# A last block of four node tiles becomes two of two, and probabilities become the weights of the weighted sums

### What does this kernel compute?

```python
# x (4096, 128); adj (4096, 4096), sparse weights, diagonal present
def gru_cell(x, h):                      # gi = x @ W_ih.T + b_ih, gh = h @ W_hh.T + b_hh
    r = sigmoid(i_r + h_r); z = sigmoid(i_z + h_z)
    n = tanh(i_n + r * h_n)
    return (1 - z) * n + z * h

h = maximum(layernorm(x), 0)
agg = adj @ h
msg = relu(agg @ W_msg.T + b_msg)
x = x + gru_cell(msg, h)                 # 4096 nodes

h = maximum(layernorm(x), 0)
norm2 = norm(h, axis=1, keepdims=True)
cos = beta * (h @ h.T) / (norm2 @ norm2.T + 1e-7)
masked = cos + (1 - adj) * -1e9
x = x + softmax(masked, axis=1) @ h
```

### Which lines change?

- The blocks are (4, 4, 4, 4, 4, 4, 4, 2, 2) tiles. A block of two has 256 columns; one slot then holds two tiles of sources. Every step of the chain of a small block works on half the columns.
- The products of the recurrent weights 4 and 5 with `h` are issued in a step of their own (`h parts`), ahead of the message product.
- The weighted sums use 128-column pieces of the probabilities as stationary weights and 128 columns of values as the moving operand, four pieces times three matmuls per tile. `OUT` comes out with nodes on partitions; the copy of `OUT` and the four turns are gone. The ones of the denominators hold the scale.
- The split is whole for 25 loads rather than 30 beyond the first block; ten more pieces of 1024 columns are split.
- All places in the slot order are new, and the small blocks have two tables of their own.

```diff
+BLOCKS = (4, 4, 4, 4, 4, 4, 4, 2, 2)
-AHEAD = 4
+AHEAD = 3
-WHOLE_LOADS = ((2, 5, 7), (0, 1, 2, 3, 4, 6), (1, 3, 4, 6), (1, 3, 4, 6), (2, 3, 4, 6), (2, 3, 4, 6), (2, 3, 4, 6), (2, 3, 4, 6))
+WHOLE_LOADS = ((4,), (0, 1, 2, 3, 4, 5), (3, 4, 5), (3, 4, 5), (3, 4, 5), (3, 4, 5), (3, 4, 5), (3, 4, 6, 7))
...
 STEP = {
-    "sums taken": 0, "h turned": 0, "msg product": 1, "hT": 0, "msgT": 0, "r, z and hn products": 3, "r, z and hn": 6,
...
+    "sums taken": 0, "h turned": -11, "msg product": 0, "hT": 0, "msgT": 0, "r, z and hn products": 2,
+    "r, z and hn": 10, "in product": 5, "reset part": 5, "kept part": 6, "candidate's argument": 6, "candidate": 10,
+    "gate": 7, "gru turned": 8, "residual": 8, "norms": 16, "invert": 15, "invert again": 15, "normalise": 15,
+    "h1 normalised": 20, "values high": 23, "keys turned": 20, "keys high": 22, "keys low": 20, "values low": 23,
+    "norms kept": 20, "h parts": 2,
+}
+PRE_STEP = {
+    "sums taken": 2, "h turned": -10, "msg product": 2, "hT": -2, "msgT": 7, "r, z and hn products": 5,
...
 LAST_STEP = {
-    "sums taken": 0, "h turned": 0, "msg product": 2, "hT": 0, "msgT": 1, "r, z and hn products": 6, "r, z and hn": 5,
...
+    "sums taken": 4, "h turned": -7, "msg product": 9, "hT": 3, "msgT": 11, "r, z and hn products": 14,
+    "r, z and hn": 16, "in product": 18, "reset part": 13, "kept part": 16, "candidate's argument": 15,
+    "candidate": 29, "gate": 18, "gru turned": 20, "residual": 32, "norms": 35, "invert": 32, "invert again": 32,
+    "normalise": 32, "h1 normalised": 37, "values high": 37, "keys turned": 39, "keys high": 42, "keys low": 46,
+    "values low": 42, "norms kept": 48, "h parts": 13,
 }
-ADD, EXP, SUM, LOW, WEIGH = 1, 2, 5, 3, 7
-SPACING, TAIL_SPACING = 8, 2
+ADD, EXP, SUM, LOW, WEIGH = 1, 5, 7, 6, 10
+SPACING, TAIL_SPACING = 8, 3
...
+            for j in range(first, first + tiles):
+                at = CH * (u % H) + w * (j - first)
+                sums, part = AGG[c % 2][:, 0:w], slice(at, at + w)
...
+        def h_parts(g):
+
+            h = hT[:, g % 2, 0:width(g)]
+            pe.wait_ge(s_hT, g + 1)
+            if g:
+                pe.wait_ge(s_kl, g)
+            else:
+                pe.wait_ge(s_w, 16)
+            product(GC[:, 0:width(g)], 4, h, stop=False)
+            product(GA[:, 0:width(g)], 5, h, stop=False)
...
         def gates(g):
-            product(GC, 4, h, stop=False)
-            product(GC, 1, msgT[:, :], start=False).then_inc(s_rps, 1)
-            product(GB, 6, h)
-            product(GA, 5, h, stop=False)
-            product(GA, 2, msgT[:, :], start=False).then_inc(s_zps, 1)
+            product(GC[:, 0:w], 1, msg, start=False).then_inc(s_rps, 1)
+            product(GB[:, 0:w], 6, hT[:, g % 2, 0:w])
+            product(GA[:, 0:w], 2, msg, start=False).then_inc(s_zps, 1)
...
-        def turn_weighted(weighted, turned):
+        def add_weighted(t, hi, lo):
+
             for r in range(R):
-                if r % 2 == 0:
-                    pe.wait_ge(weighted, r // 2 + 1)
-                last = turn(block_cols(TURNED[r // 2], r % 2), block_cols(weighted_t, r))
-                if r % 2:
-                    last.then_inc(turned, 1)
+                sums, final = block_cols(OUT, r), t == NT - 1
+                nc.tensor.matmul(sums, lhsT=block_cols(hi, r), rhs=vals_hi[:, t, :], start=t == 0 and r == 0, stop=False,
+                                 skip_group_check=True)
+                nc.tensor.matmul(sums, lhsT=block_cols(hi, r), rhs=vals_lo[:, t, :], start=False, stop=False, skip_group_check=True)
+                last = nc.tensor.matmul(sums, lhsT=block_cols(lo, r), rhs=vals_hi[:, t, :], start=False, stop=final,
+                                        skip_group_check=True)
+            return last
...
-            nc.tensor.matmul(OUT, lhsT=vals_hi[:, t, :], rhs=hi, start=t == 0, stop=False)
-            nc.tensor.matmul(OUT, lhsT=vals_hi[:, t, :], rhs=lo, start=False, stop=False)
-            nc.tensor.matmul(OUT, lhsT=vals_lo[:, t, :], rhs=hi, start=False, stop=t == NT - 1).then_inc(s_pv, 1)
+            add_weighted(t, hi, lo).then_inc(s_pv, 1)
...
         pe.wait_ge(s_flag, 1)
-        pe.wait_ge(s_qn, NCH)
-        turn_weighted(s_wt, s_ops)
```

More of the change, by code:

```diff
@@ L10 @@
 R = CH // P
-NCH = N // CH
 NT = N // P
[L13 to L17, removed]
+Q, H = 4, 2
+BLOCKS = (4, 4, 4, 4, 4, 4, 4, 2, 2)
+NB = len(BLOCKS)
+TILE0 = tuple(sum(BLOCKS[:b]) for b in range(NB))
+UNIT = NT // Q
+UNITS = UNIT * NT
+END = tuple(UNIT * (t + r) for t, r in zip(TILE0, BLOCKS))
+NPC = END[0] // 2
+NPIECE = UNITS // 2
+NLOAD = NPIECE // 2
+NMASK = NT // Q
+LOAD = Q * CH
 OWN = 0
@@ new lines @@
+    "r, z and hn": 10, "in product": 5, "reset part": 5, "kept part": 6, "candidate's argument": 6, "candidate": 10,
[5 more added lines that the diff above has]
+    "sums taken": 2, "h turned": -10, "msg product": 2, "hT": -2, "msgT": 7, "r, z and hn products": 5,
+    "r, z and hn": 9, "in product": 6, "reset part": 6, "kept part": 6, "candidate's argument": 6, "candidate": 9,
+    "gate": 8, "gru turned": 9, "residual": 12, "norms": 15, "invert": 14, "invert again": 16, "normalise": 16,
+    "h1 normalised": 20, "values high": 28, "keys turned": 23, "keys high": 25, "keys low": 23, "values low": 33,
+    "norms kept": 22, "h parts": 5,
@@ L40 @@
 }
 LAST_STEP = {
-    "sums taken": 0, "h turned": 0, "msg product": 2, "hT": 0, "msgT": 1, "r, z and hn products": 6, "r, z and hn": 5,
[L43 to L46, removed]
-}
-ADD, EXP, SUM, LOW, WEIGH = 1, 2, 5, 3, 7
@@ L66, in load_order, with block_of, step_of @@
     return sorted(range(NLOAD), key=lambda i: (2 * i if whole(2 * i) else 2 * i - AHEAD, i))
+def block_of(tile):
+    return max(b for b in range(NB) if TILE0[b] <= tile)
+def step_of(b):
+    return (STEP, PRE_STEP, LAST_STEP)[max(b - NB + 3, 0)]
 def tile_slots():
@@ L72, in tile_slots @@
     for t in range(NT):
-        g = t // R
-        first = NT * (g + 1) + (STEP if g < NCH - 1 else LAST_STEP)["keys low"] + 1
-        s = max(s + (SPACING if s < NCH * NT else TAIL_SPACING), first)
+        b = block_of(t)
+        s = max(s + (SPACING if s < UNITS else TAIL_SPACING), END[b] + step_of(b)["keys low"] + 1)
         slots.append(s)
@@ L83, in build_program @@
     ALU, ACT, AX = mybir.AluOpType, mybir.ActivationFunctionType, mybir.AxisListType
-    adj_in = nc.dram_tensor("adj_t", [NCH, NT // Q, P, Q, CH], f32, kind="ExternalInput").ap()
+    adj_in = nc.dram_tensor("adj_t", [NLOAD, P, LOAD], f32, kind="ExternalInput").ap()
     x_in = nc.dram_tensor("x_nodes", [P, NT, D], f32, kind="ExternalInput").ap()
@@ L258, in build_program @@
     LAST = SLOT[-1] + max(ADD, EXP, SUM, LOW, WEIGH) + 1
-    UNITS = NCH * NT
     ORDER = load_order()
     PLACE = {load: place - MRING for place, load in enumerate(ORDER)}
-    MASK_SLOT = [SLOT[R * g] - 2 for g in range(NCH)]
-    MASK_LOAD = {SLOT[R * (g - MRING + 1) - 1] + ADD + 1: g for g in range(MRING, NCH)}
-    AT = {step: {NT * (g + 1) + (STEP if g < NCH - 1 else LAST_STEP)[step]: g for g in range(NCH)} for step in STEP}
+    MASK_SLOT = [SLOT[Q * g] - MASK_LEAD for g in range(NMASK)]
+    MASK_LOAD = {SLOT[Q * (g - MRING + 1) - 1] + ADD + 1: g for g in range(MRING, NMASK)}
+    AT = {step: {END[b] + step_of(b)[step]: b for b in range(NB)} for step in STEP}
     FLAG_SLOT = UNITS + LAST_STEP["norms kept"]
@@ L300, in piece @@
         load, half = n // 2, n % 2
-        home = ring[:, PLACE[load] % RING, :, :] if load >= MRING else mring[:, load, :, :]
-        return home[:, H * half:H * (half + 1), :]
+        home = ring[:, PLACE[load] % RING, :] if load >= MRING else mring[:, load, :, :].rearrange("p q c -> p (q c)")
+        return home[:, LOAD // 2 * half:LOAD // 2 * (half + 1)]
     def wait_piece(engine, n):
@@ L314, in masks, with nodes, width, cols @@
         return mring[:, g % MRING, :, :]
[L316 to L320, removed]
+    def nodes(b):
+        return slice(TILE0[b], TILE0[b] + BLOCKS[b])
+    def width(b):
+        return P * BLOCKS[b]
+    def cols(b):
+        return slice(P * TILE0[b], P * (TILE0[b] + BLOCKS[b]))
     block = ctx.enter_context(nc.Block())
@@ L367, in _ @@
         with sp.If(eps_counts > 0):
-            for g in range(NCH):
+            for g in range(NMASK):
                 if g:
-                    sp.wait_ge(s_gadd, R * g)
-                sp.dma_start(mring[:, 0, :, :], adj_in[OWN, g, :, :, :]).then_inc(s_gmask, 16)
+                    sp.wait_ge(s_gadd, Q * g)
+                sp.dma_start(masks(0).rearrange("p q c -> p (q c)"), adj_in[g, :, :]).then_inc(s_gmask, 16)
             sp.wait_ge(s_go, 1)
@@ L421, in take_h @@
                 act.wait_ge(s_g, g - 1)
-            nc.scalar.activation(hT[:, g % 2, :], GA, ACT.Copy, scale=1.0 / (H_SCALE * A_SCALE)).then_inc(s_hT, 1)
+            nc.scalar.activation(hT[:, g % 2, 0:width(g)], GA[:, 0:width(g)], ACT.Copy, scale=1.0 / (H_SCALE * A_SCALE)).then_inc(s_hT, 1)
```

(106 more changed lines are left out.)

122 lines of the change are left out of this document (58 added, 64 removed).

### What did one profiled run look like?

The page is one execution under the profiler, slowest core; times in us unless marked ns, Lnnn a source line. Parts: engine busy times, 40 slices in busy tenths (PEclk is TensorE's granted clock), DMA queues, the critical chain, the costliest instruction groups (busy, mean ns, idle before and its releaser), DMA issues.

```text
span 384.5 us, 4790 instructions; the slowest of 8 cores (380.1 to 384.5 us)
## 1 busy us (share of the span) xinstructions
PE 323.8 (84%) x1069; PEld 142.9 (37%) x1069; DVE 259.1 (67%) x577; ACT 190.7 (50%) x379; POOL 1.2 (0%) x9
## 2 busy tenths in 40 slices
PE   0689959989997999799989999899979997994283
PEld 0244414434443444344434443344434443441131
DVE  3789945786487747893689557782878278726762
ACT  0629014284465554673558354763655445434462
POOL 1000000000000000000000000000000000000000
PEclk9999969989998999999999999899989999998569
DMA  5999980688439963599079925994299806000000
GB/s 121 375 333 327 334 308 7 241 301 280 157 109 282 342 222 140 169 333 352 21 238 304 334 111 182 299 319 185 106 270 318 288 3 220 2 0 0 1 0 34
DMA packets 11119, 76.58 MB, mean 199 GB/s; under 512 B 1488, under 2 KB 1488, under 8 KB 2000
## 3 DMA queue, kind: packets, MB, share of 16 engines
q1 hardware_dynamic: 10800, 76.22, 59.7%
q10 hardware_dynamic: 288, 0.00, 0.0%
HBM read 75.96 MB, written 0.26 MB: 198 GB/s over the span
## 4 chain that ended last, share of the span: by engine, by line
PE 53%; DVE 22%; issue 9%; ACT 8%; DMA 4%; DVEq 1%; SPq 0%; ACTq 0%
PE ps L888 14%; PE ps L902 13%; DVE hT L611 5%; PE ps L895 4%; PE ps L896 4%; PE ps L897 4%; DMA xs<-x_nodes 4%; PE ps L867 4%; ACT h1n L470 3%; DVE p L739 2%; PE ps L956 2%; PE ps L988 2%; PE ps L989 2%; PE ps L957 2%; PE ps L958 2%
## 5 line engine op out<-in xcount | busy, mean ns | idle before, releaser
L888 PE MATMUL ps<-adj_ring,h 128*128 128x512 f32 x288 | 134.0, 602 | 0.0
L888 PEld LDWEIGHTS ps<-adj_ring,h 128*128 128x128 f32 x288 | 53.9, 191 | 52.7 <-issue 48.7
L592 DVE SCALAR_TENSOR_TENSOR split_lo<-adj_ring,split_hi 128x1024 f16<-128x1024 f32 x52 | 63.1, 1221 | 6.5 <-ACT split_hi L406 4.3
L406 ACT ACTIVATE split_hi<-adj_ring 128x1024 f16<-128x1024 f32 x52 | 51.7, 1044 | 0.3 <-DMA adj_ring<-adj_t 0.3
L483 ACT ACTIVATE p_hi<-p,p_bias 128x512 f16<-128x512 f32 x32 | 23.1, 721 | 46.4 <-DVE p L739 45.1
L895 PE MATMUL ps<-split_hi,h_hi 128*128 128x512 f16 x104 | 40.2, 386 | 0.0
L896 PE MATMUL ps<-split_lo,h_hi 128*128 128x512 f16 x104 | 40.0, 385 | 0.0
L897 PE MATMUL ps<-split_hi,h_lo 128*128 128x512 f16 x104 | 39.9, 384 | 0.0
L634 DVE SCALAR_TENSOR_TENSOR tT<-rT,qn 128x512 f32<-128x512 f32 x8 | 5.5, 692 | 47.3 <-ACT qn L437 47.3
L739 DVE SCALAR_TENSOR_TENSOR p<-mask_ring,ps 128x512 f32<-128x512 f32 x32 | 21.9, 686 | 17.3 <-PE ps L958 15.6
L902 PE MATMUL ps<-hT,wT 128*128 128x512 f32 x48 | 24.7, 625 | 4.8 <-ACT msgT L428 4.8
(11 more groups left out here) (109 smaller groups left out, 381.7 us busy)
## 6 DMA issues: line engine op xcount, KB each, us to landing
adj_ring<-adj_t SPq DMA_DIRECT2D x62, 1024.0 KB, 8.7
mask_ring<-adj_t SPq DMA_DIRECT2D x8, 1024.0 KB, 7.0
xs<-x_nodes SPq DMA_DIRECT2D x1, 1280.0 KB, 14.5
xs<-x_nodes SPq DMA_DIRECT2D x1, 512.0 KB, 8.4
wT<-weights_t SPq DMA_DIRECT2D x1, 448.0 KB, 25.8
xs<-x_nodes SPq DMA_DIRECT2D x1, 256.0 KB, 3.5
out_nodes<-x_rest SPq DMA_DIRECT2D x1, 256.0 KB, 3.1
bias<-biases ACTq DMA_DIRECT2D x1, 3.5 KB, 3.7
```

The source lines that it names most:

```text
L406: nc.scalar.activation(split_hi[:, split_buffer(n), :, :], piece(n), ACT.Copy, scale=A_SCALE).then_inc(s_hi, 1)
L592: nc.vector.scalar_tensor_tensor(out=split_lo[:, split_buffer(n), :, :], in0=piece(n), scalar=A_SCALE, in1=split_hi[:, split_buffer(n), :, ...
L888: last = nc.tensor.matmul(AGG[c % 2], lhsT=h0[:, j, :], rhs=piece(n)[:, u % H, :], start=j == 0, stop=j == NT - 1)
```

### How long did it take before?

| what | value |
|---|---|
| time, median of 3 | 386.16 us (385.52 to 386.94) |
| the profiled execution | 386.12 us, span 384.5 us on core 1 |
| PE busy, 80 to 320 us | 37.0 to 38.3 us of each 40 |
| PE idle before turned keys (waits, 80 to 320 us) | 9.8 us, before turned gates 3.7, before message products 2.0 |
| granted TensorE clock, 320:350 / 350:360 / 360:370 / 370:385 us | 1.00 / 0.60 / 0.50 / 0.84 of full |
| a 512-column f16 matmul in the chain of waits | 0.22 us |
| ScalarE high part / VectorE low part of 1024 columns | 1.04 us / 1.22 us, 52 of each |
| DVE busy, ACT busy | 259.1 us (67%), 190.7 us (50%) |

### Did it help?

Change in run time: -6.8%.

The kernel after takes 360.56 us (median of four, 360.14 to 360.63) against 386.55 us for the kernel before beside it: ratio 0.9325, 95% interval 0.9296 to 0.9353, 26.0 us less. The forecast was 370 us, 362 to 378.

What follows compares the result with a forecast made beforehand. TensorE was taken to bound the kernel up to about 336 us, then one chain behind the last sums. Terms: 386 - 15 (tail) - 3 (stretch before) = 368, stated as 370 us, range 362 to 378.

Steps and rivals of the forecast that it cites:

- Some of the 15 us idle before products and turns should go as well: 3 us.: Before the tail, on TensorE: part of the 15 us idle ahead of products and turns goes, 3 us saved.
- a fixed order with many new places rarely keeps all: Whole kernel: reason given for saying 370 us where the terms summed to 368.
- The last block's chain at half width saves 12 us, 3 taken back for the tiles that now lie between its steps: 9.: Tail, last sums to first logits: 256 columns instead of 512 save 12 us, 3 taken back for tiles 26 to 29.
- the steps summed to 14: Tail, small blocks: 12 us from the half-width chain less 3, plus 5 from two tiles behind it.
- Two tiles behind the chain instead of four save 5 us.: Tail, behind the last chain: the 11.7 us between the last two chain rows become about 6.5, 5 us saved.
- Twenty units of the adjacency sums (matmul steps of 512 columns) from f32 to split save 4 us.: Before the tail, on TensorE: twenty units go from 0.86 us in f32 to 0.65 split, 4 us less.
- Twelve matmuls of 128 columns cost 54 to 79 ns each, likeliest 4 us in all.: Weighted sums: 0.65 to 0.95 us a tile, at 26 tiles up to 8 us more, likeliest 4.
- Copy and turns at the end: 1.3 us.: Tail, end of kernel: the copy of the sums and the turns go, 1.3 us saved.
- The strongest way to a slower kernel: Loads unhidden +8 us, split stalls 6 us, tail gain mostly eaten: 387 us; within 0.5% 0.03, slower 0.03.
- the 15 that were forecast: Tail behind the last sums: all its savings together, about 15 us gained.
- the 3: Stretch before the tail: f32 to split and less idle time, against dearer weighted sums, gain about 3 us.

### Why was the prediction wrong, and what made the kernel faster?

**The main cause is the new order of the instructions on each engine, not the smaller blocks or the new weighted sums.** The order is fixed by slots: each step of each engine has its place in a common count of slots, with one matmul step (unit) of the adjacency sums in each slot up to 256. With these places alone changed (eight blocks of four, 30 loads in f32 though not all the same ones, old weighted sums with turns) the kernel took 369.9 us against 385.1 us beside it, 15.3 of the 26.0 us. Undone one at a time in the changed kernel, the small blocks gave back 4.9 us (365.5 us), five more f32 loads 2.2 (362.7 us), the old weighted sums 0.8 (361.4 us, not told apart from noise). That sums to 23.2 us; the other 2.8 are what the parts are worth only together, or scatter of comparisons made at different times. The whole gain of the places lies ahead of the last adjacency sum; with four tiles in the last block they made the stretch behind it 3.4 us longer (49.8 against 46.4 us), and the small blocks were undone at these same last places, so their 4.9 us may be too high.

How the order does it shows in one block. The chain from the turned gates to the turned keys (residual, statistics, norms, inverse roots, normalised rows) takes about as long in both orders. These are the two turns in the timeline of PE, and between them the step that makes the normalised rows (h1n) on ScalarE, in the kernel before:

```profile
150.05 0.63 PE L867 MATMUL ps<-ident,gT 128*128 128x128 f32 x4 [0.52 <-DVE gT L650]
...
159.77 1.28 ACT L470 ACTIVATE h1n<-z,ln_y 128x128 f32<-128x128 f32 x4 [2.40 <-DVE h_scale L687]
...
161.30 0.63 PE L867 MATMUL ps<-ident,h1n 128*128 128x128 f32 x4 [2.03 <-ACT h1n L470]
```

And in the kernel with only the new places:

```profile
142.82 0.63 PE L895 MATMUL ps<-ident,gT 128*128 128x128 f32 x4
...
152.33 1.28 ACT L495 ACTIVATE h1n<-z,ln_y 128x128 f32<-128x128 f32 x4 [0.30 <-DVE h_scale L715]
...
154.25 0.60 PE L895 MATMUL ps<-ident,h1n 128*128 128x128 f32 x4
```

The rows are ready 11.0 us after the first turn starts in one and 10.8 us in the other. Before, the nine slots between the turns held 9.2 us of matmuls and TensorE ran dry for 2.03 us; now twelve slots hold 11.4 us and it does not wait. The taken sums of consecutive blocks were 40.4 us apart (135.15 to 175.59) and are 37.7 (128.24 to 165.90) with the places alone. Over the stretch from the first message product to the last adjacency sum TensorE's waits fell by 13.7 us (24.5 to 10.8). The time by which the granted clock was short of full fell by 8.6 us (10.2 to 1.6); it stood at 1.00 from 86 us to 326 us, where the kernel before had stretches at 0.83. Together, with some time counted twice, that covers the 20.8 us by which the last sum came earlier. That the clock fell because of these waits is not shown: in three of the seven 10 us stretches of the kernel before in which TensorE was busy for only 7.9 to 8.3 us it stayed at 1.00.

It takes the whole order, though. In the kernel before, moving the turned keys two slots later (and the tiles by one) cut this wait from 13.8 to 2.0 us and made the kernel slower, 413.7 us, as four other waits grew. The changed kernel with the chain steps of the first seven blocks at their old places took 407.9 us. Which places within the new order matter most is open, and so is the part of the recurrent products' own step and of the choice of f32 loads in it; the old order as a whole with the small blocks was not tried.

Point by point:

- *"Some of the 15 us idle before products and turns should go as well: 3 us."* This step failed, and it alone is larger than the miss of 9.4 us. I read the idle time as a price of the chain and the new places as a nuisance ("a fixed order with many new places rarely keeps all"), not as the change's main gain. From 80 to 320 us, where the 15 us were read, those waits fell to 2.0 us, with 6.0 us of others new; from the first message product to the last adjacency sum all waits together fell by 12.2 us (24.5 to 12.3). The time short of full clock fell there by 6.8 us (10.2 to 3.4), a term that the sum had not at all.
- *The last block's chain at half width saves 12 us, 3 taken back for the tiles that now lie between its steps: 9.* Mis-sized: from the copy of the last sums to the first logits it fell from 28.3 to 24.4 us, 3.9. At the same places a block of four took 32.3 us for it, so the half width itself saved 7.9 us, and the new last places cost 4.0 us of it. The logits of four tiles instead of two now lie between the last sum and the last block's own; VectorE was 5.4 of 6 us busy from 330 to 336 us, with masks, sums and low parts among the chain's steps, and the copy starts 2.0 us after the last sum instead of 0.6.
- *Nothing ahead of the last sums was charged for the small blocks.* Missing term: the first part of the chain of the first one runs there, and with eight blocks of four the last sum was done 4.6 us earlier (315.6 against 320.2). Net of it the small blocks brought 4.9 us of the kernel's time, where the steps summed to 14.
- *Two tiles behind the chain instead of four save 5 us.* Measured 3.4 (11.6 to 8.2 us, where the sum had 6.5). The granted clock was 0.50 from 336 us on: the six logit matmuls took 0.43 to 0.58 us each, and the pieces of both weighted sums started 107 ns apart, 1.3 us a tile. Before, the first logits of the last block ran so too, but from 372 us on the clock was 0.97.
- *Twenty units of the adjacency sums (matmul steps of 512 columns) from f32 to split save 4 us.* Right in direction; with them back in f32 the changed kernel took 2.2 us more.
- *Twelve matmuls of 128 columns cost 54 to 79 ns each, likeliest 4 us in all.* Too high: at full clock they started 56 ns apart, 0.67 us a tile against 0.65, under 1 us in all. The page "TensorE: Matmul & The Clock Gate" of the Trainium skill, section "Back-to-back issue gap", gives about 81 ns for a sustained stream of loads and matmuls of 128 columns and about 56 ns for the isolated gap. The stream here ran at 56 ns, and the measurement decides.
- *Copy and turns at the end: 1.3 us.* The end shrank from 5.9 to 4.1 us in the traces, but putting the old weighted sums back with their copy and turns cost only 0.8 us.
- *The strongest way to a slower kernel: loads that do not hide, stalls of the sums by ten more splits, and the tail's tiles eating most of the chain's gain.* The first two did not come: matmuls started 56 ns apart, and TensorE's waits show no split piece, though VectorE rose from 67% to 76% busy. The third came in part: 3.9 us were left of 9.

In sum the tail gained 7.7 us, half of the 15 that were forecast, and the stretch before it 18.0 us, six times the 3; the two errors partly hid each other. That the total came within 9.4 us of the forecast is partly luck.

### What carries over to other kernels?

Where engines run a fixed order and one of them bounds, add up its waits and the time short of full clock over the steady stretch: that, 24.5 + 10.2 us here, is what a better order could bring at most, and it can be more than the work that a rewrite removes; the new order took 20.8 us of it. Compare the duration of each side chain with the matmul work that the order puts beside it (an 11 us chain against 9.2 or 11.4 us of matmuls). But move the whole order, not one step, and look at all waits together: here one moved place traded one wait for four.

### What was not expected of the hardware?

- 128-column f16 matmuls, each with its own 128x128 f16 weights, start every 56 ns at full clock (107 ns at half, as in the last tile), so changing weights for each costs next to nothing beside three matmuls of 512 columns (0.67 against 0.65 us).
- With no work added and nothing moved by more than two slots, the kernel became 28.6 us slower (385.1 to 413.7).
- The granted clock did not follow the waits: with 24.5 us of them in the kernel before it was short of full by 10.2 us, and with 44.4 us in the kernel with the keys turned two slots later by 10.3 us.
